# v's store begun by ScalarE on its own queue, and the tiles that transfers touch placed at multiples of 512 bytes

## What was changed

The store of v leaves SyncE's list. ScalarE begins it on its own queue, behind its two copies of v and ahead of `power(1)`. SyncE's list becomes: store k, store q, load k, load q, load v. No transfer is added or taken away, and no byte of any.

The order in which the tiles are declared, and so their place in SBUF, changes as well. The small tiles `stats`, `mv`, `rs` and `halves` (336 bytes a partition) stood between `XT` and `CTX`; they now stand first, with `pairs` (16 bytes). Tiles whose size is no multiple of 512 bytes and which stood among the large ones go to the end. With that, each tile that a large transfer reads or writes lies at a multiple of 512 bytes in its partition.

```diff
+        stats = sb("stats", [P, NT, 6])
+        mv = sb("mv", [P, NT, 2])
+        rs = sb("rs", [P, 2, NT])
+        halves = sb("halves", [P, HT])
+        pairs = sb("pairs", [P, NP4])
         X = sb("X", [P, NT, D])
         XN = sb("XN", [P, NT, D])
         XT = sb("XT", [P, N])
         warm = XT[:, N - P:N]
-        stats = sb("stats", [P, NT, 6])
-        mv = sb("mv", [P, NT, 2])
-        rs = sb("rs", [P, 2, NT])
-        halves = sb("halves", [P, HT])
         CTX = sb("CTX", [P, NT, DC])
...
-        perm = sb("perm", [P, P], bf16)
...
-        em8 = sb("em8", [P, NT, E0])
-        jconst = sb("jconst", [P, NC, E1], int32)
...
-        cols = sb("cols", [P, 34])
-        Wgate = sb("Wgate", [P, GW])
...
-        BT = sb("BT", [P, NS])
...
-        Wg = sb("Wg", [P, E1])
...
-        pairs = sb("pairs", [P, NP4])
-        evens = sb("evens", [P, 2])
-        mx0 = sb("mx0", [P, NU, NPAIR])
...
+        perm = sb("perm", [P, P], bf16)
+        em8 = sb("em8", [P, NT, E0])
+        jconst = sb("jconst", [P, NC, E1], int32)
+        cols = sb("cols", [P, 34])
+        Wgate = sb("Wgate", [P, GW])
+        BT = sb("BT", [P, NS])
+        Wg = sb("Wg", [P, E1])
+        evens = sb("evens", [P, 2])
+        mx0 = sb("mx0", [P, NU, NPAIR])
         sm = sb("sm", [P, NT + 2, 3, 8])
...
             store(1, k_copied, st_k)
             store(0, q_copied, st_q)
             load(1, st_k, Wb[:, 0:N], ld_kh)
-            store(2, v_copied, st_v)
             load(0, st_q, QL, ld_qh)
             load(2, st_v, Wb[:, N:2 * N], ld_vh)
...
+            def store_values():
+                act.wait_ge(v_copied, 2)
+                act.dma_start(qkv_d[2].rearrange("(h e) (c x) -> e c h x", e=HD, c=CH).rearrange("e c h x -> (e c) h x"),
+                              QKVT[:, 2, :].rearrange("p (h x) -> p h x", x=S)).then_inc(st_v, 16)
...
             project(0, 2)
             project(1, 2)
+            store_values()
             power(1)
             power(2)
             context(1)
```

More of the change, by code:

```diff
@@ L173, in decoder_kernel @@
         Q1T = att[:, 0:4 * N].rearrange("p (a n) -> p a n", a=4)
+        WvT = V2[:, :, :].rearrange("p c s -> p (c s)")[:, 0:NHP * DC].rearrange("p (h c) -> p h c", c=DC)
+        perm = sb("perm", [P, P], bf16)
[7 more added lines that the diff above has]
+        mx0 = sb("mx0", [P, NU, NPAIR])
         sm = sb("sm", [P, NT + 2, 3, 8])
-        WvT = V2[:, :, :].rearrange("p c s -> p (c s)")[:, 0:NHP * DC].rearrange("p (h c) -> p h c", c=DC)
         rt = sb("rt", [P, 10, NT, E0])
```

## The computation

```python
def _L0_attn_ref(inputs, qkv_kernel, qkv_bias):
    hidden, heads = (128, 16)
    qkv = jnp.einsum('bse,ef->bsf', inputs, qkv_kernel) + qkv_bias
    qkv_heads = qkv.reshape(b, heads, s, -1)
    q, k, v = jnp.split(qkv_heads, 3, axis=-1)
    scale = 1.0 / np.sqrt(2.0 * hidden)
    qk = jnp.einsum('bhse,bhte->bhst', q, k) * scale
    mask = jnp.triu(jnp.full((s, s), -jnp.inf, dtype=jnp.float32), k=1)
    attn = jax.nn.softmax(qk + mask, axis=-1)
    return jnp.einsum('bhst,bhte->bhse', attn, v).reshape(b, s, e)
...
x = x + _L0_attn_ref(_layernorm(x, axis=-1), L0_attn_qkv_kernel, L0_attn_qkv_bias)
x = x + _L0_xattn_ref(_layernorm(x, axis=-1), ctx_768, ...)
...
```

## The kernel as it stood

| | before |
|---|---|
| time, median of 3 runs | 244.63 us (244.57 to 245.01) |
| profiled execution: its own time | 244.58 us |
| profiled execution: span | 242.8 us |
| TensorE busy | 231.7 us (95%) |
| VectorE busy | 173.6 us (71%) |
| ScalarE busy | 143.1 us (59%) |
| DMA's share of the chain that ended last | 6% |
| packets under 512 bytes | 11320 of 22342 |

### Profiler output for the unedited kernel

One profiled execution on the slowest core, in us unless ns is written; L12 is line 12 of the kernel. 1 busy time (PEld: TensorE's weight loads), 2 busy tenths in 40 slices (PEclk: granted clock), 3 DMA queues, 4 the chain that ended last, 5 costly groups with the idle time before them and its releaser, 6 DMA issues.

```text
span 242.8 us, 5266 instructions
## 1 busy us (share of the span) xinstructions
PE 231.7 (95%) x1889; PEld 150.4 (62%) x1889; DVE 173.6 (71%) x577; ACT 143.1 (59%) x293; POOL 79.3 (33%) x137
## 2 busy tenths in 40 slices
PE   8997899999999999999998899999889999999995
PEld 8555677764445657475675433478666667378775
DVE  4456989883958667517224999799875888768995
ACT  0857699955455759575774456774457354525350
POOL 4797930010020275566875130147610000000000
PEclk9999999999999999999999999999999999999999
DMA  4997960305800000000000000000000000000003
GB/s 134 189 260 212 315 154 24 114 40 166 280 0 3 3 0 0 0 4 0 0 4 0 1 0 0 3 3 3 4 1 3 0 0 0 0 4 0 0 3 86
DMA packets 22342, 12.22 MB, mean 50 GB/s; under 512 B 11320, under 2 KB 21309, under 8 KB 22317
## 3 DMA queue, kind: packets, MB, share of 16 engines
q1 hardware_dynamic: 21277, 11.53, 16.7%
q0 software_dynamic: 80, 0.20, 0.8%
q10 hardware_dynamic: 960, 0.16, 0.4%
HBM read 8.74 MB, written 3.15 MB: 49 GB/s over the span
## 4 chain that ended last, share of the span: by engine, by line
PE 70%; DVE 9%; DMA 6%; issue 5%; ACT 4%; POOL 4%; SPq 0%; DVEq 0%; POOLq 0%; ACTq 0%
PE bank L1099 12%; PE bank L1111 10%; PE bank L731 6%; PE bank L995 6%; PE bank L963 5%; PE bank L976 5%; PE bank L726 3%; PE bank L689 3%; DMA V<-q_scratch 2%; PE bank L753 2%; POOL Es L566 2%; PE bank L1015 2%; DMA X<-in_x 2%; PE bank L1034 2%; PE bank L818 2%
## 5 line engine op out<-in xcount | busy, mean ns | idle before, releaser
L553 POOL TENSOR_TENSOR X<-X,att 128x128 f32<-128x128 f32 x72 | 30.9, 462 | 26.3 <-ACT att L1564 26.2
L477 POOL TENSOR_TENSOR rs<-rs,halves 128x4 f32<-128x4 f32 x14 | 14.3, 1024 | 60.1 <-DVE rs L1872 56.9
L1099 PE MATMUL bank<-XT,Wb 128*128 128x512 f32 x64 | 30.2, 599 | 0.7 <-ACT XT L1432 0.7
L1111 PEld LDWEIGHTS bank<-Wb,att 128*128 128x128 f32 x224 | 26.4, 192 | 2.7 <-issue 2.4
L1600 ACT ACTIVATE att<-bank 128x512 f32<-128x512 f32 x32 | 18.4, 603 | 16.3 <-PE bank L1099 10.7
L1111 PE MATMUL bank<-Wb,att 128*128 128x128 f32 x224 | 27.4, 277 | 0.0
L2038 DVE SCALAR_TENSOR_TENSOR att<-bank,cols,att 128x512 f32<-128x512 f32 x18 | 13.5, 750 | 19.4 <-PE bank L995 9.1
L1564 ACT ACTIVATE att<-bank,comb 128x128 f32<-128x128 f32 x72 | 20.1, 381 | 5.4 <-PE bank L995 5.4
L995 PEld LDWEIGHTS bank<-W2a,att 128*128 128x128 f32 x144 | 18.2, 191 | 6.2 <-issue 4.2
L995 PE MATMUL bank<-W2a,att 128*128 128x128 f32 x144 | 18.8, 277 | 0.0
L1553 ACT ACTIVATE att<-bank,cols 128x512 f32<-128x512 f32 x18 | 12.5, 694 | 10.6 <-DVE att L2038 10.4
(11 more groups left out here) (234 smaller groups left out, 455.3 us busy)
## 6 DMA issues: line engine op xcount, KB each, us to landing
o_scratch<-big SPq DMA_DIRECT2D x2, 512.0 KB, 2.8
Wb<-in_L_ffn_W SPq DMA_DIRECT2D x1, 1024.0 KB, 5.0
Wb<-in_L_ffn_W SPq DMA_DIRECT2D x8, 128.0 KB, 3.2
X<-in_x SPq DMA_DIRECT2D x2, 256.0 KB, 3.2
k_scratch<-QKVT SPq DMA_DIRECT2D x1, 512.0 KB, 3.3
q_scratch<-QKVT SPq DMA_DIRECT2D x1, 512.0 KB, 3.4
Wb<-k_scratch SPq DMA_DIRECT2D x1, 512.0 KB, 3.4
v_scratch<-QKVT SPq DMA_DIRECT2D x1, 512.0 KB, 5.2
```

Source lines behind the costliest of these rows:

```text
L477: nc.gpsimd.tensor_tensor(rs[:, 0, cut], rs[:, 1, cut], halves[:, :], ALU.pow).then_inc(l_root[h], 1)
L553: nc.gpsimd.tensor_tensor(X[:, h * HT + t, :], X[:, h * HT + t, :], part0[:, i % 2, t, :], ALU.add).then_inc(f_acc, 1)
L1099: mm(bank[i % 4][:, :], W1b[:, e, f * P:(f + 1) * P], XT[:, half(h)], start=True, stop=True).then_inc(m_up, 1)
L1111: last = mm(bank[4 + h][:, t * P:(t + 1) * P], hid[:, e % 2, f, tile], W2b[:, e, f, :], start=(f == 0), stop=(f == F1 - 1))
```

## Forecast, written ahead of the run

Behind the attention stage TensorE was taken as the bound, carrying a shift at the front to the end. +0.3 us at the first scores and -0.7 us for aligned tiles gave -0.4 us: 244.2 us, range 243.0 to 245.3.

## Measured

About level: a run takes 0.39% more time than it did.

The changed kernel takes 245.64 us (median of 8 runs, 245.22 to 246.18); the kernel before took 244.57 us in the same comparison (8 runs, 244.12 to 245.01). The ratio is 1.0039, with a 95% interval of 1.0027 to 1.0050: slower by 0.4%, about 1 us. The profiled execution took 245.69 us, with a span of 243.9 us against 242.8 us before.

What follows compares the result with a forecast made beforehand.

Steps and rivals of the forecast that it cites:

- has less in front of it and should land perhaps a microsecond or two earlier: q's load, with v's store off its queue, lands 1 to 2 us earlier; at most 0.19 us of that gives time back.
- the sum: Whole kernel: +0.3 us at the first scores and -0.7 us from tile placement, together -0.4 us.
- the term for aligned tiles: Input's load, store of the attention's first-half output and its reload, 9.30 us together: aligned rows take 7% off, -0.7 us.
- ScalarE's issue, less what an earlier q gives back: At the first scores: beginning v's store costs ScalarE about 0.5 us, q's earlier landing returns 0.2 us, net +0.3 us.
- The strongest way to the other side: Placement gives nothing, full queues hold ScalarE's issue, scores start over 1 us later: 245.7 us; chance of slower 0.25.

## Afterwards

### Why the prediction was wrong

**The main cause.** With v's store on ScalarE's queue, q's load on SyncE's queue holds it up, and v comes too late. Both were in flight together before the change as well: on SyncE's one queue the load was begun 0.40 us behind the store. There the store landed first, 5.2 us after its issue, and the load 1.2 us behind it. On two queues the load lands first and the store 1.5 us behind it, and from the issue of the store until both have landed it takes 7.30 us in place of 6.43. v's store takes 7.3 us (7.5 and 8.8 us in two other traces) in place of 5.2, so v's load is begun some 2 us later and lands after ScalarE has come for it. The number that shows it: with q's load cut from 512 to 32 KB (GpSimd fills the rest of its tile with zeros) and all else as changed, the store landed in 5.4 us, ScalarE did not wait for v, and the time was 245.11 us, where the changed kernel on the same chip took 246.01 and the kernel before 244.97. So 0.90 of the loss of 1.04 us went when the load was cut. In the traces of these two kernels 0.31 us of their difference arise ahead of the change, in TensorE's warm-up, and 0.80 us between ScalarE's copies of v and its copy of v's heads; q's earlier landing gave nothing, as the widening of the queries came 8.03 us after the copies of v in both. With the tiles at their old places the store's move alone took 1.0049 times as long as the kernel before; with the store at its old place the tiles' move gave 0.9994.

**q's load "has less in front of it and should land perhaps a microsecond or two earlier": wrong.** The work ahead of q's load on its queue did not vanish, it went beside it. q's load was issued at 17.89 us in place of 17.56 and took 5.6 us in place of 6.0, so that it landed no more than 0.1 us earlier; with the store moved alone it took 7.4 us and landed later than before. The Trainium skill says this in "DMA: Bandwidth & Descriptors", section "Issuing engines are not separate DMA queues": transfers begun by different engines end up on the same 16 DMA engines and interleave, and only the time of beginning them is saved. The trace agrees, with the numbers above, and adds that the two together were slower on two queues than behind each other on one. From the issue of v's store until about when the first of the two had landed (the store before, q's load after) the engines moved 274 GB/s before and 235 GB/s after (start:end us, length, busy time of TensorE, its weight loads, VectorE, ScalarE, GpSimd, granted clock, DMA share, GB/s; before first):

```profile
17.16:22.40 5.24, 4.19 (x31) 3.51 (x31) 2.76 (x7) 2.87 (x7) 3.87 (x4) 1.00 0.90 274
```

```profile
17.65:23.60 5.95, 4.37 (x32) 3.64 (x32) 2.89 (x7) 3.14 (x7) 3.46 (x4) 1.00 0.91 235
```

The DMA share, the mean busy share of the 16 DMA engines, is the same, 0.90 and 0.91: the engines were as busy and moved less. Why two queues go slower was not isolated.

**v itself was left out of the sum.** This is the step that failed, together with the term for aligned tiles below. The prediction followed q, whose load was on the chain, and never asked when v would land. v had slack before: its load was begun at 22.41 us, took 3.4 us, and ScalarE came for it at 27.15 us, 1.3 us after it had landed. The change ate that slack and more: v's load was begun at 24.97 us, landed at 28.2, and ScalarE waited 0.28 us (0.70 us in a second trace of the same kernel). Counted from ScalarE's copies of v, its copy of v's heads came 11.29 us later before, and 11.89 and 12.31 us later in the two traces of the changed kernel.

**ScalarE's issue, less what an earlier q gives back, moves the first scores by 0.3 us: about right, not measurable in time.** ScalarE's issue took 0.39 us. The first scores came 8.67 us after ScalarE's copies of v before and 8.88 us after them in both traces of the changed kernel, 0.21 us more. With an issue of a 16 KB transfer put there alone, ScalarE's copy of v's heads came 0.25 us later, but the timed runs gave a ratio of 0.9999 (0.9983 to 1.0014). So the rest of the loss came behind the first scores, where the prediction had no term.

**Aligned tiles take 7% off the 9.30 us of the input's load, the store of the attention's output and its reload, or 0.7 us: wrong, they gave nothing.** The 7% had no row behind them, and the placement does not act on every transfer as the prediction has it. In the built programs the tiles of the attention's output and of its reload (`big` and `OT`) lay at multiples of 512 bytes in the kernel before too, and so did those of q, k and v (`QKVT`, `Wb`, `V2`): `big` at byte 113664, which is 222 times 512, `OT` at 199680, `QKVT` at 101376. Of the three transfers in the term only the input's got a new alignment, from byte 16512, 128 past a multiple of 512, to 16896. Its two loads took 3.0 to 3.2 us at the median in the three traces with the old places and 2.9 to 3.3 us in the five with the new ones. With the placement alone the store of the attention's output took 3.07 us in place of 3.01, its reload 2.56 in place of 2.51, and the ratio was 0.9994 with an interval of 0.9975 to 1.0012, which is -0.6 to +0.3 us. So this placement gave nothing; what alignment is worth to the attention's transfers no run here shows, as none had them on other tiles. The Trainium skill says in "DMA: Bandwidth & Descriptors", section "How a descriptor splits into AXI transactions", that a descriptor that does not start at a 256-byte boundary has its first read start at the boundary below and fetch bytes that are not used. No run here shows what that costs.

**The strongest way to the other side** named 245.7 us, close to what was measured, by luck: there ScalarE was to be held at the issue by full queues and the placement to give nothing. The issue was not held (0.39 us), and SyncE, which the issue of q's load had held for 1.51 us behind v's store, was held for 0.34 us; the second half, the placement, came true.

**What stays open.** In the traces of the changed kernel and of the kernel before, 0.50 us of the difference of 1.1 us arise ahead of the change, in TensorE's warm-up (matmuls on a filled tile from 1.1 us on, ahead of the first real work), which took 7.16 us in place of 6.19. Its matmuls go at 6 or 7 in a whole microsecond at first and at 11 or 12 later. In six more traces the record begins at 4.54 us (the placement alone), 7.07 (the store alone), 5.29 (a small transfer more), 4.21 (q's load cut), 5.98 (the changed kernel again) and 5.35 us (q's load held), and the warm-up took 6.13, 7.34, 6.49, 5.97, 6.82 and 6.52 us. The three latest are those in which v's store runs beside the whole of q's load from another queue, some 10 us after the warm-up, which no run here explains; how much of the timed loss lies in the warm-up is open too. It does not make the whole loss: the second trace of the changed kernel took 0.76 us more than the median of the kernel before on its chip, and its copies of v start only 0.16 us later than in the trace of the kernel before.

### What to carry to other kernels

Moving a transfer to another engine's queue added no DMA bandwidth here: ask what will run beside it, and count the landing of both, since two that stood behind each other on one queue may take longer on two (7.30 us in place of 6.43). When one of two transfers is on the critical path, check the slack of the other before you take away the order that served it first. Alignment of tiles is worth a term in a sum only when a row shows a transfer that the placement slows, and when the tile's address before shows that the placement moves it at all.

### What the runs showed of the hardware

v's 512 KB store was not slowed by q's load behind it on the same queue, but by the same load on another. It took 5.2 to 5.4 us in the three kernels with the load behind it on SyncE's queue, 5.4 us on ScalarE's queue with the load cut to 32 KB or held until the store had landed, and 7.3, 7.5 and 8.8 us on ScalarE's queue with the whole load on SyncE's. From the issue of the store until both had landed it took 6.4 to 6.7 us on one queue, 7.3 to 8.8 us on two at once, and 9.0 us with the load held.

TensorE's clock fell after a wait of 2.41 us. In the run in which q's load was held, TensorE sat idle for it, and from about 29.2 to 32.7 us the granted clock was 0.50, the 1.2 GHz level, although TensorE had been at work again since 26.97 us (start:end us, length, busy time of TensorE, its weight loads, VectorE, ScalarE, GpSimd, granted clock, DMA share, GB/s):

```profile
27.00:29.00 2.00, 1.63 (x11) 1.11 (x12) 1.68 (x4) 0.68 (x2) 1.81 (x3) 1.00 1.10 321
29.00:30.00 1.00, 1.00 (x6) 0.78 (x8) 1.00 (x3) 0.58 (x2) 1.00 (x1) 0.62 1.15 345
30.00:31.00 1.00, 1.00 (x8) 0.72 (x6) 0.59 (x1) 1.00 (x3) 0.91 (x2) 0.50 0.86 257
31.00:32.00 1.00, 1.00 (x6) 0.45 (x3) 0.34 (x1) 0.25 (x1) 1.00 (x1) 0.50 1.15 344
32.00:33.00 1.00, 1.00 (x8) 1.00 (x7) 1.00 (x3) 0.00 (x0) 0.72 (x2) 0.67 0.84 195
33.00:34.00 1.00, 1.00 (x12) 0.78 (x12) 1.00 (x2) 0.80 (x2) 0.00 (x0) 1.00 1.07 355
```

Four transposes of v that took 0.66 us before took 1.12 us there. q landed 2.5 us later than in the kernel before and the kernel took 3.8 us longer, so a late transfer cost more than its own wait.
